# One DVE instruction per tile in the loop over x: the comparison and the product of four tiles, split

## The chip, the cores and the metric

The kernel runs on one core of one Trainium2 chip. The time is device microseconds of one launch, as the median of several runs. The profile is one further execution of the same program, recorded by the hardware profiler.

## The reference

Two graph layers over 6250 nodes with 256 features and 106250 edges, sorted by target node. Each is followed by a residual sum and a layer norm. Only the first layer matters for the change:

```python
src = node_in[edge_src]
s0, s1 = src[:, :64], src[:, 64:].reshape(-1, 64, 3)
a0, a1 = edge_attr[:, 0:1], edge_attr[:, 1:4]
out0 = alpha * ((s0 * a0) @ w_00_0 + inv_sqrt3 * einsum('eim,em,io->eo', s1, a1, w_11_0))
out1 = alpha * (einsum('ei,io,em->eom', s0, w_01_1, a1) + einsum('eim,io->eom', s1 * a0[:, :, None], w_10_1))
messages = concatenate([out0, out1.reshape(-1, 192)], axis=1) * msg_rad
agg = segment_sum(messages, edge_dst, num_segments=6250) / 4.0
```

`msg_rad` is one number per edge from a small network on `edge_attr_10`. The second layer gathers the new node rows twice, in both directions of the edges, sums them with edge weights, and passes them through gates.

## The kernel before, in words

Edges are taken in tiles of P = 128, one edge per partition. Four tiles (U = 4) are a group, or step; four groups (R = 4) are a round. There are 928 tiles, 232 groups and ROUNDS = 58 rounds. Nodes lie in 49 blocks of 128, and each pair of tiles belongs to one block. The list of tiles is padded: the records behind the last real edge are zero, so each of their edges gathers row 0 of x.

The stages follow each other: the small network and the sorted list, the loop over x (first layer), the node stage, a loop that scatters weighted rows to DRAM, a loop that gathers the rows of the new nodes (second layer), and the gates. The order of the work is written out by hand for each engine, with semaphores between them.

In the loop over x the engines do this for group g = R*i + r:

- POOL (`gathers`, L521) issues four indirect DMAs, each of which gathers 128 rows of x into one tile of `rows_buf`. A slot of `rows_buf` is used again by the fourth group after, so POOL waits for that group's index (`idx`) and for PE's use of the slot (`sums`).
- DVE compares the local node number of every edge with a row of 0 to 127: `onehot`, 4 x 128 elements in a partition (L1169). Both operands lie in SBUF. It signals `s_flags`. Then it waits for the rows to land (`got`), writes the index of the group four ahead (L1137), multiplies the 192 last features of each edge by its three attributes: `prod`, 4 x 192 elements (L1176, both operands in SBUF); adds one finished PSUM bank to `acc` (L1150, one operand in PSUM); makes part of `msg` (L1183, both in SBUF); sums `prod` over the three (L1186, one input), which signals `hot`; and adds the second bank (L1150). At the start of each round it loads the block numbers from SBUF and shifts the next round's node numbers (L1145).
- ACT makes the other part of `msg` from the landed rows (L614, nine instructions) and `onehot_w`, the comparison scaled by an attribute (L619, four instructions, after `s_flags`), and signals `scaled`.
- PE waits for `hot` and `scaled`, and sums the group into two PSUM banks (L784, L786), eight matmuls, the last of which signals `sums`.

DVE keeps its own order with a chain of counts on one semaphore: `own.step` adds one increment, `own.settle` waits for all so far, and `own.loop(i, n)` says that a trip of the loop makes n of them. The semaphores `s_flags`, `hot`, `idx` and `added` each count what the other engines, or DVE's additions, wait for.

Of the kernel before, what the change touches and what calls it, by code (L numbers as in the profile page):

```python
# [5 lines left out]
P = 128  # L6
N, E, D, MUL = 6250, 106250, 256, 64
# [22 lines left out]
U = 4  # L30
R = 4
UT = U * R
# [3 lines left out]
DIN, SLOC, SW = 0, 1, 2  # L36
# [15 lines left out]
ALU = mybir.AluOpType  # L52
# [37 lines left out]
def build(nc, x, src_t, dst_t, attr_t, iw_t, ow_t, emb, w_big, fc1, fc2,  # L90
          gamma, beta, w_in_t, b_in, w_out_t, b_out, w_x2i, b_x2i, w_h2h, out):
    with ExitStack() as ctx:
        def sb(name, shape, dt=F32):
            return ctx.enter_context(nc.sbuf_tensor(name, shape, dt))

        def sem(name):
            return ctx.enter_context(nc.semaphore(name))
# [12 lines left out]
        onehot = sb("onehot", [P, 2, U, P])  # L110
        onehot_w = sb("onehot_w", [P, 2, U, P])
        prod = sb("prod", [P, U, MUL, 3])
        srt = sb("srt", [P, T + UT, FD])
# [15 lines left out]
        iota_row = sb("iota_row", [P, P])  # L129
# [108 lines left out]
        s_pass, s_flags = sem("s_pass"), sem("s_flags")  # L238
# [752 lines left out]
        def _(dve):  # L991
            own = Chain(dve, s_dve)
            V = nc.vector
# [137 lines left out]
            def load_blocks(place, n):  # L1131
                regs = block_regs[:n]
                dve.load(regs, block_dst[0:1, bass.ds(place, n)])
                return [dve.snap(r, min_val=0, max_val=NB - 1) for r in regs]

            def put_index(k, r, t):
                V.tensor_copy(idx_stage[:, r, :], srt[:, t, DIN]).then_inc(k["idx"], 1)  # L1137
# [4 lines left out]
            def in_block(i):  # L1142
                loc = srt[:, bass.ds(UT * i, UT), SLOC].rearrange("p (q j) -> p q j", j=2)
                minus = base_row[:, bass.ds(2 * R * i, 2 * R)].unsqueeze(2).to_broadcast([P, 2 * R, 2])
                own.step(V.tensor_tensor(loc, loc, minus, ALU.add))  # L1145

            def add0(blk, pair, count):
                to = acc[:, bass.ds(blk * AD, 2 * D)]
                dve.wait_ge(k0["added"], count)
                V.tensor_tensor(to, to, ps[pair][:, :], ALU.add).then_inc(k0["added"], 1)  # L1150
# [7 lines left out]
            own.ordered(V.memset(acc[:, 0:ACT_ZERO], 0.0))  # L1158
            dve.wait_ge(s_zero_acc, 1)
            with dve.Fori(0, ROUNDS) as i:  # L1160
                own.loop(i, R + 1)
                own.settle()
                blocks = load_blocks(2 * R * i, 2 * R)
                dve.wait_ge(s_pairs, i + 2)
                in_block(i + 1)
                for r in range(R):
                    g, t = rows_buf[:, U * r:U * r + U, :], bass.ds(UT * i + U * r, U)
                    dve.wait_ge(k0["sums"], R * i + r + R - 1)
                    V.tensor_tensor(onehot[:, r % 2, :, :], srt[:, t, SLOC:SLOC + 1].to_broadcast([P, U, P]),  # L1169
                                    iota_row[:, :].unsqueeze(1).to_broadcast([P, U, P]), ALU.is_equal  # L1170
                                    ).then_inc(s_flags, 1)
                    dve.wait_ge(k0["got"][r], 16 * U * (i + 1))
                    put_index(k0, r, bass.ds(UT * i + UT + U * r, U))
                    s1 = g[:, :, MUL:D].rearrange("p u (i m) -> p u i m", m=3)
                    dve.wait_ge(k0["hot"], R * i + r + 1)
                    own.step(V.tensor_tensor(prod[:, :, :, :], s1,  # L1176
                                             srt[:, t, SW + 1:SW + 4].unsqueeze(2).to_broadcast([P, U, MUL, 3]),
                                             ALU.mult))
                    n = 2 * r
                    add0(blocks[n], (n - 4) % (2 * R), LAG + 2 * R * i + n)  # L1180
                    own.settle()
                    last = srt[:, bass.ds(UT * i + U * r + U - 1, 1), SW + 1:SW + 4].rearrange("p a m -> p (a m)")
                    V.tensor_tensor(msg[:, r % 2, U - 1, 0:3 * MUL].rearrange("p (m i) -> p m i", m=3),  # L1183
                                    rows_buf[:, U * r + U - 1, 0:MUL].unsqueeze(1).to_broadcast([P, 3, MUL]),
                                    last.unsqueeze(2).to_broadcast([P, 3, MUL]), ALU.mult)
                    V.tensor_reduce(msg[:, r % 2, :, 3 * MUL:D], prod[:, :, :, :], mybir.AxisListType.X, ALU.add  # L1186
                                    ).then_inc(k0["hot"], 1)
                    add0(blocks[n + 1], (n - 3) % (2 * R), LAG + 2 * R * i + n + 1)
                own.end(ROUNDS)
# [391 lines left out]
```

## Time and profile before

| | |
|---|---|
| median of 3 runs | 4440.09 us (4437.15 to 4444.98) |
| the profiled execution | 4445.15 us |
| its span, first to last instruction | 4443.4 us |
| busy share | PE 74%, POOL 68%, DVE 63%, PE weight load 54%, ACT 40% |
| POOL gathers of x (L521) | 928, 947.5 us busy, mean 1021 ns |
| DVE comparison (L1169) | 232, 159.3 us busy, mean 686 ns |
| DVE product (L1176) | 232, 222.5 us busy, mean 959 ns |

The engines work side by side, so their shares don't add up. A matmul's end is modelled. POOL's busy time of an indirect DMA is that of its issue; the rows land later, on the DMA engines. Idle time is listed with the instruction behind it, and with what ended it.

### The profile page before, as it was taken

The page shows a single profiled execution, that of the slowest core. Times are in us where ns is not written, and L with a number is a line of the kernel's source. Part 1 is how long each engine was busy: PE and PEld are TensorE (multiplying, and loading weights), DVE is VectorE, ACT ScalarE, POOL GpSimd, SP SyncE. Part 2 cuts the span into 40 slices and gives each one's busy share as a digit, 9 for nine tenths or more (in the row PEclk, how much of TensorE's full clock was granted, in tenths as well). Part 3 has the DMA queues.
Part 4 walks back from the last instruction along what each step waited for, and adds up shares of the span by engine and source line. Part 5 has one row for each costly group of instructions (what it writes and reads, how often), then busy time and mean ns, then how long its engine had stood idle before and what let it go on. Part 6 is the DMA issues. An engine that isn't in the chain of part 4 may idle for free.

```text
span 4443.4 us, 70764 instructions
## 1 busy us (share of the span) xinstructions
PE 3279.8 (74%) x12521; PEld 2393.3 (54%) x12522; DVE 2802.5 (63%) x5991; ACT 1778.0 (40%) x5411; POOL 3039.0 (68%) x3056
## 2 busy tenths in 40 slices
PE   8856777776776687666666666588888888887798
PEld 3345555555555576444455444376767775444432
DVE  7477777777777555555555555466666665444367
ACT  7266666666666323333333333322222222222233
POOL 6567777777777217777777777777777777666611
PEclk9989999999999898888778888799999999888788
DMA  2144443333335772222222222387778776545854
GB/s 87 42 97 107 107 106 101 99 99 99 99 99 92 148 253 102 103 102 103 103 102 102 103 102 103 127 245 243 241 234 242 236 240 183 153 149 149 115 156 145
DMA packets 385093, 612.63 MB, mean 138 GB/s; under 512 B 180498, under 2 KB 206844, under 8 KB 384796
## 3 DMA queue, kind: packets, MB, share of 16 engines
q0 software_dynamic: 133632, 366.51, 29.4%
q1 hardware_dynamic: 251420, 245.67, 18.3%
q8 instruction: 14, 0.23, 0.0%
q14 instruction: 27, 0.22, 0.0%
HBM read 419.54 MB, written 192.40 MB: 138 GB/s over the span
## 4 chain that ended last, share of the span: by engine, by line
PE 33%; DMA 20%; issue 17%; DVE 13%; ACT 6%; POOL 6%; DVEq 3%; ACTq 1%; POOLq 0%; SPq 0%
DMA edge_rows<-rows_buf,idx_out 7%; DMA rows_buf<-in_x,idx_stage 7%; PE ps L909 5%; PE ps L784 5%; PE ps L938 4%; PE ps L786 4%; PE ps L849 4%; DMA rows_buf<-x_rows,idx_stage 4%; PE ps L919 4%; POOL msg L472 2%; POOL rows_buf L521 2%; DMA msg<-edge_rows 2%; PE ps L809 2%; DVE msg L1293 2%; ACT msg L614 2%
## 5 line engine op out<-in xcount | busy, mean ns | idle before, releaser
L521 POOL DMA_INDIRECT rows_buf<-x_rows,idx_stage x928 | 985.5, 1062 | 375.5 <-issue 218.6
L521 POOL DMA_INDIRECT rows_buf<-in_x,idx_stage x928 | 947.5, 1021 | 322.9 <-issue 234.0
L555 POOL DMA_INDIRECT edge_rows<-rows_buf,idx_out x928 | 914.1, 985 | 301.8 <-issue 202.2
L784 PE MATMUL ps<-rows_buf,onehot_w 128*128 128x256 f32 x1856 | 583.9, 397 | 406.0 <-ACT onehot_w L619 186.1
L645 ACT ACTIVATE rows_buf<-ps,srt 128x257 f32<-128x257 f32 x928 | 399.1, 476 | 794.5 <-PE ps L849 522.9
L614 ACT ACTIVATE msg<-rows_buf,srt 128x64 f32<-128x64 f32 x2088 | 523.9, 334 | 452.4 <-DMA rows_buf<-in_x,idx_stage 448.6
L909 PE MATMUL ps<-rows_buf,onehot_w 128*128 128x257 f32 x1856 | 511.5, 424 | 240.8 <-ACT onehot_w L675 155.2
L784 PEld LDWEIGHTS ps<-rows_buf,onehot_w 128*128 128x128 f32 x1856 | 338.6, 192 | 535.3 <-DVE acc L1150 457.0
L675 ACT ACTIVATE onehot_w<-onehot,srt 128x128 f32<-128x128 f32 x928 | 296.5, 390 | 786.2 <-DVE onehot L1409 739.5
L849 PE MATMUL ps<-acc,onehot 128*128 x1856 | 566.5, 460 | 4.2 <-ACT rows_buf L645 4.2
L909 PEld LDWEIGHTS ps<-rows_buf,onehot_w 128*128 128x128 f32 x1856 | 375.2, 209 | 347.3 <-DVE acc L1399 169.8
L786 PE MATMUL ps<-msg,onehot 128*128 128x256 f32 x1856 | 558.1, 383 | 0.0
L834 PE MATMUL ps<-ident,loc_stage 128*128 128x128 f32 x928 | 181.6, 329 | 411.5 <-DVE loc_stage L1284 411.3
L849 PEld LDWEIGHTS ps<-acc,onehot 128*128 128x128 f32 x1856 | 417.7, 237 | 71.2 <-issue 5.0
L919 PE MATMUL ps<-msg,wbig 128*128 128x257 f32 x1856 | 442.4, 388 | 1.4 <-DVE acc L1404 1.1
L919 PEld LDWEIGHTS ps<-msg,wbig 128*128 128x128 f32 x1856 | 362.3, 196 | 60.8 <-DVE acc L1404 4.5
L834 PEld LDWEIGHTS ps<-ident,loc_stage 128*128 128x128 f32 x928 | 121.1, 163 | 505.9 <-DVE loc_stage L1284 496.1
L786 PEld LDWEIGHTS ps<-msg,onehot 128*128 128x128 f32 x1856 | 357.6, 193 | 50.9
L1150 DVE TENSOR_TENSOR acc<-acc,ps 128x512 f32 x468 | 317.9, 679 | 6.8 <-PE ps L786 6.4
L1322 DVE COPY rows_buf<-srt 128x4 f32 (+1 forms) x232 | 41.2, 178 | 430.4 <-DMA edge_rows<-rows_buf,idx_out 430.4
L619 ACT ACTIVATE onehot_w<-onehot,srt 128x128 f32<-128x128 f32 x928 | 292.9, 386 | 5.8 <-DVE onehot L1169 5.8
L1137 DVE CAST idx_stage<-srt 128x4 int32 (+1 forms) x472 | 85.2, 182 | 320.5 <-DMA rows_buf<-in_x,idx_stage 267.0
(244 smaller groups left out, 4459.1 us busy)
## 6 DMA issues: line engine op xcount, KB each, us to landing
msg<-edge_rows SPq DMA_DIRECT2D x232, 516.0 KB, 4.4
edge_rows<-prod SPq DMA_DIRECT2D x104, 258.0 KB, 8.2
gate_parts<-msg SPq DMA_DIRECT2D x49, 512.0 KB, 3.5
srt<-gate_parts SPq DMA_DIRECT2D x49, 512.0 KB, 3.3
rows_buf<-in_x,idx_stage POOLq DMA_INDIRECT x928, 2.8
edge_rows<-rows_buf,idx_out POOLq DMA_INDIRECT x928, 2.5
rows_buf<-x_rows,idx_stage POOLq DMA_INDIRECT x928
srt<-rec_list SPq DMA_DIRECT2D x464, 8.0 KB
```

The lines of the kernel that those rows point to most:

```text
L521: pool.indirect_dma_start(out=rows_buf[:, U * r + u, 0:width], out_offset=None, in_=table, in_offset=bass.IndirectOffsetOnAxis(ap=idx_stag ...
L555: pool.indirect_dma_start(out=rows_dram, out_offset=bass.IndirectOffsetOnAxis(ap=idx_out[:, r, u:u + 1], axis=0), in_=rows_buf[:, U * r + ...
L614: nc.scalar.activation(msg[:, r % 2, u, MUL * m:MUL * m + MUL], rows_buf[:, U * r + u, 0:MUL], ACT.Copy, scale=cm)
L645: nc.scalar.activation(rows_buf[:, U * r + u, 0:XD], ps[2 + u][:, 0:XD], ACT.Copy, scale=w).then_inc(o["ready"], 1)
L675: ins = nc.scalar.activation(onehot_w[:, r % 2, u, :], onehot[:, r % 2, u, :], ACT.Copy, scale=w)
L784: pe.matmul(bank[:, 0:D], onehot_w[:, r % 2, u, :], rows_buf[:, U * r + u, 0:D], start=u % 2 == 0, stop=False, skip_group_check=True)
L786: ins = pe.matmul(bank[:, D:2 * D], onehot[:, r % 2, u, :], msg[:, r % 2, u, :], start=False, stop=u % 2 == 1, skip_group_check=True)
L834: ins = pe.transpose(ps[r % 2][:, P * u:P * u + P], loc_stage[:, r % 2, u:u + 1].to_broadcast([P, P]), ident[:, :])
L849: pe.matmul(ps[2 + u][:, 0:XD], onehot[:, r % 2, u, :], acc[:, bass.ds(AD * blocks[2 * r + u // 2], XD)], start=True, stop=True).then_inc( ...
L909: ins = pe.matmul(bank[:, 0:XD], onehot_w[:, r % 2, u, :], rows_buf[:, U * r + u, 0:XD], start=u % 2 == 0, stop=u % 2 == 1, skip_group_che ...
L919: ins = pe.matmul(bank[:, 0:XD], hot_out[:, n % 2, u, :], out_ring[n % 3][:, XR * u:XR * u + XD], start=u % 2 == 0, stop=u % 2 == 1, skip_ ...
L1150: V.tensor_tensor(to, to, ps[pair][:, :], ALU.add).then_inc(k0["added"], 1)
```

## The change

The comparison L1169 and the product L1176, each one instruction over the four tiles of a group, become four instructions over one tile each. The comparison signals `s_flags` once, with its fourth instruction. Each product adds one to DVE's own chain, so a round makes R * U + 1 increments and not R + 1. The values are the same.

```diff
-                own.loop(i, R + 1)
+                own.loop(i, R * U + 1)
...
-                    V.tensor_tensor(onehot[:, r % 2, :, :], srt[:, t, SLOC:SLOC + 1].to_broadcast([P, U, P]),
-                                    iota_row[:, :].unsqueeze(1).to_broadcast([P, U, P]), ALU.is_equal
-                                    ).then_inc(s_flags, 1)
+                    for u in range(U):
+                        one = bass.ds(UT * i + U * r + u, 1)
+                        ins = V.tensor_tensor(onehot[:, r % 2, u:u + 1, :],
+                                              srt[:, one, SLOC:SLOC + 1].to_broadcast([P, 1, P]),
+                                              iota_row[:, :].unsqueeze(1), ALU.is_equal)
+                    ins.then_inc(s_flags, 1)
...
-                    own.step(V.tensor_tensor(prod[:, :, :, :], s1,
-                                             srt[:, t, SW + 1:SW + 4].unsqueeze(2).to_broadcast([P, U, MUL, 3]),
-                                             ALU.mult))
+                    for u in range(U):
+                        one = bass.ds(UT * i + U * r + u, 1)
+                        own.step(V.tensor_tensor(prod[:, u:u + 1, :, :], s1[:, u:u + 1],
+                                                 srt[:, one, SW + 1:SW + 4].unsqueeze(2).to_broadcast([P, 1, MUL, 3]),
+                                                 ALU.mult))
```

## Rows read from the trace of the kernel before

**Rows 1.** The page: busy us, share of the span and instructions of each engine.

```profile
PE 3279.8 (74%) x12521; PEld 2393.3 (54%) x12522; DVE 2802.5 (63%) x5991; ACT 1778.0 (40%) x5411; POOL 3039.0 (68%) x3056
```

**Rows 2.** Groups of DVE by shape: count, busy us, mean ns, idle us before.

```profile
L1176 DVE TENSOR_TENSOR prod<-rows_buf,srt 128x768 f32<-128x768 f32 x232 | 222.5, 959 | 4.8
...
L1183 DVE TENSOR_TENSOR msg<-rows_buf,srt 128x192 f32<-128x192 f32 x232 | 81.6, 352 | 0.0
```

**Rows 3.** The line L1169: ns least/median/most, first and last start in us.

```profile
L1169 DVE TENSOR_TENSOR onehot<-srt,iota_row x232: 678/685/694, 247.2 to 1483.5; 128x512 f32<-128x512 f32 x116
```

**Rows 4.** Timeline, one step: start us, duration us, engine, line, count, idle before.

```profile
799.90 0.69 DVE L1169 TENSOR_TENSOR onehot<-srt,iota_row 128x512 f32<-128x512 f32 x1
800.03 1.37 POOL L521 DMA_INDIRECT rows_buf<-in_x,idx_stage  x1 [0.30 <-issue]
...
801.71 0.95 POOL L521 DMA_INDIRECT rows_buf<-in_x,idx_stage  x1 [0.30 <-issue]
...
801.86 0.96 DVE L1176 TENSOR_TENSOR prod<-rows_buf,srt 128x768 f32<-128x768 f32 x1
...
802.74 0.68 DVE L1150 TENSOR_TENSOR acc<-acc,ps 128x512 f32 x1
...
802.96 0.95 POOL L521 DMA_INDIRECT rows_buf<-in_x,idx_stage  x1 [0.30 <-issue]
...
803.33 0.35 DVE L1183 TENSOR_TENSOR msg<-rows_buf,srt 128x192 f32<-128x192 f32 x1
803.60 0.95 DVE L1186 TENSOR_REDUCE msg<-prod 128x256 f32<-128x768 f32 x1
803.87 1.26 ACT L619 ACTIVATE onehot_w<-onehot,srt 128x128 f32<-128x128 f32 x4
...
804.47 0.68 DVE L1150 TENSOR_TENSOR acc<-acc,ps 128x512 f32 x1
805.06 0.69 DVE L1169 TENSOR_TENSOR onehot<-srt,iota_row 128x512 f32<-128x512 f32 x1
...
805.46 1.11 POOL L521 DMA_INDIRECT rows_buf<-in_x,idx_stage  x1 [0.30 <-issue]
...
808.49 0.59 PE L786 MATMUL ps<-msg,onehot 128*128 128x256 f32 x2
```

**Rows 5.** The line L521 from 260 to 1398 us: durations, and landing of its DMAs.

```profile
L521 POOL DMA_INDIRECT rows_buf<-in_x,idx_stage x858: 942/946/1382, 260.1 to 1397.7; - x172
...
DMA to landing us min/median/max: 2.7/2.8/3.8
```

**Rows 6.** Groups of POOL from 260 to 1398 us.

```profile
L521 POOL DMA_INDIRECT rows_buf<-in_x,idx_stage x858 | 877.5, 1023 | 261.4 <-issue 214.1 <-PE ps L786 46.9 <-DVE idx_stage L1137 0.3
```

**Rows 7.** Timeline, a gather that starts under L1176.

```profile
1199.79 0.96 DVE L1176 TENSOR_TENSOR prod<-rows_buf,srt 128x768 f32<-128x768 f32 x1
1200.43 1.13 POOL L521 DMA_INDIRECT rows_buf<-in_x,idx_stage  x1 [0.30 <-issue]
```

**Rows 8.** The line L614 from 1000 to 1300 us: ACT's register operations.

```profile
L614 ACTq FUSED_REGOPS  x506: 46/52/69, 1003.2 to 1300.0; - x169
```

**Rows 9.** Groups of DVE by shape, 260 to 1398 us.

```profile
L1137 DVE CAST idx_stage<-srt 128x4 int32 x215 | 39.4, 183 | 234.9 <-DMA rows_buf<-in_x,idx_stage 234.9
```

**Rows 10.** Timeline of DVE, the first step of a round.

```profile
1008.59 0.17 DVE L1137 CAST idx_stage<-srt 128x4 int32 x1 [0.83 <-DMA rows_buf<-in_x,idx_stage]
```

**Rows 11.** Timeline of the last loop: a gather beside two DVE instructions in a row.

```profile
3773.97 0.75 DVE L1436 SCALAR_TENSOR_TENSOR msg<-v_out,msg 128x512 f32<-128x512 f32 x1
3774.09 1.46 POOL L521 DMA_INDIRECT rows_buf<-x_rows,idx_stage  x1 [0.30 <-issue]
3774.64 0.42 DVE L1438 TENSOR_TENSOR msg<-msg,bn_b 128x256 f32<-128x256 f32 x1
```

**Rows 12.** The line L521 from 1400 to 1500 us.

```profile
L521 POOL DMA_INDIRECT rows_buf<-in_x,idx_stage x52: 942/946/1598, 1398.9 to 1473.9; - x52
...
DMA to landing us min/median/max: 3.6/9.1/14.8
```

## The prediction, made before the change was run

> **What bounds the kernel now.** I read the page's engine table, then its costliest groups, then one step of the loop over x in order of time, then the waits and groups of that loop.
>
> The page has PE at 74%, POOL at 68% and DVE at 63% of the span [rows 1]; no engine stands out, because the kernel is a row of stages with different limits. The edited lines L1169 and L1176 run only in the loop over x, 232 times each [rows 2, 3]; L1169 first starts at 247.2 and last at 1483.5 us [rows 3]. So only this stage counts, and everything behind it waits for its end.
>
> In one step of that loop [rows 4] POOL starts a gather, is busy for 0.95 us, pauses 0.30 us and starts the next. Over the steady stretch, which I take as 260 to 1398 us, its 858 pauses sum to 261.4 us, 0.305 us each [rows 6]: the pause is its own and nobody's wait. A gather needs the slot that PE left four groups before. The group whose rows DVE and ACT take up near 801.7 us is summed at 809.08 us (808.49 + 0.59); the gather of 800.03 us opens the next group, that of 805.46 the one behind it, so at 5.4 us a group the slot is refilled near 816 us. POOL is never held by a consumer. The stage is bound by POOL's issue of gathers.
>
> The gathers are not all equal. The shortest and the median take 942 and 946 ns, the longest 1382 ns [rows 5], the mean is 1023 ns [rows 6]. The long ones stand at one place: a gather that starts while DVE's L1169 or L1176 runs. The gather of 800.03 us takes 1.37 us; L1169 still had 0.56 us to go (799.90 + 0.69 - 800.03), and the gather is 0.42 us over 0.95. At 805.46 us 0.29 us remained and the excess is 0.16 [rows 4]. At 1200.43 us L1176 had 0.32 us left and the gather took 0.18 us extra [rows 7]. So the excess is the rest of the DVE instruction less 0.13 us: shortly after its start the gather needs something that DVE holds until near its instruction's end. A gather that starts 0.15 us ahead of L1176 (801.71) and one that begins under L1150, whose second operand is in PSUM (802.96), take 0.95 us [rows 4]. What holds it is thus a comparison or product of two SBUF operands already running.
>
> The Trainium skill (SBUF — State Buffer, Who interferes with whom) says that a DVE instruction with two SBUF inputs contends with a GpSimd instruction that reads SBUF, the second to issue being blocked until the first ends. The trace agrees for POOL behind DVE. The same section infers that such an instruction leaves descriptor generation alone; by that the change would gain nothing, and the gathers of [rows 4, 7] speak against it.
>
> **Before, as a sum.** A gather is 0.946 + 0.305 = 1.251 us unhindered, a step 5.00 us. The excess is 4 x (1.023 - 0.946) = 0.31 us, so a step is 5.31 us. It also follows from the ends: 857 intervals in 1397.7 - 260.1 us are 1.327 us each [rows 5].
>
> **What the change does to DVE.** Three more comparisons and three more products a step. Starts are closer than durations, as an instruction begins 0.08 to 0.09 us before the one ahead ends: L1183 with 192 elements takes 0.35 us and L1186 starts 0.26 us after it; 512 elements (L1150 to L1169) 0.68 and 0.59; 768 (L1176 to L1150) 0.96 and 0.88 [rows 4]. The slope is (0.959 - 0.352) / 576 = 1.05 ns per element [rows 2], so of the 0.26 us some 0.20 is elements and 0.065 us is the price of one more instruction. A product slice is 0.35 us long, starting every 0.265 us; a comparison slice of 128 elements is 0.35 - 64 x 0.00105 = 0.285 us, every 0.20 us. Each edit adds 3 x 0.065 = 0.195 us, 0.39 us in all.
>
> The bounds of the extra instruction: below, nothing, if the overlap swallows it; above, whole durations with no overlap, 4 x 0.285 - 0.69 = 0.45 and 4 x 0.35 - 0.96 = 0.45 us, 0.90 us a step. I take 0.39, because the pairs of [rows 4] that follow each other at once all overlap and the slices have no wait between them. Each slice needs its own register operation for the moving tile address; ACT's L614, which steps through tiles in the same way, has one of 46 to 69 ns per instruction [rows 8], less than a slice; if it doubles, a comparison slice starts every 0.25 us, inside the upper bound.
>
> The Trainium skill (VectorE: DVE Perf Modes, The TRN2 errata) puts an fp32 tensor_tensor at N + 151 cycles at 0.96 GHz and advises tiles of 512 elements or more, since each instruction pays the fixed part. The durations of [rows 2] agree (192 elements: 357 ns by it, 352 here), but the starts show that about half of that part is overlapped. An estimate from the page alone, 6 x 157 ns, is 0.94 us a step.
>
> What hides the 0.39 us: DVE idles 234.9 us before 215 L1137 [rows 9], 1.09 us of the 5.31, so its own work is 4.22 us. It becomes 4.61 us against a POOL step near 5.09, with 0.48 us to spare. In the step that starts a round the idle time is 0.83 us [rows 10]; less 0.39 and the 0.22 that POOL gives up, 0.22 is left. Of the 0.39, the comparison's half lies in that idle time. The product's half delays what leads to PE: L1186 ends at 804.55 us and would end at 804.75; PE waits for ACT's L619 as well, whose four instructions end at 805.13 [rows 4]. ACT hides it, and were it not hidden, the slot slack of some 7 us would. The own-order semaphore gets 17 increments a round in place of 5, on instructions that run anyway; no wait is added. The comparisons still signal once, after the last; ACT's use is more than 3 us later.
>
> **What the change does to POOL.** The wait of a gather ends at the end of a slice, if it is let in between two of them. That is the step all hangs on. The row nearest to it is in the last loop: L1436 (3773.97 to 3774.72 us) is followed by L1438 at 3774.64, both with two SBUF operands and no wait between them. The gather of 3774.09 us takes 1.46 us, 0.51 us over; the rest of L1436 is 0.63 us, less 0.12. Had it waited for L1438's end too, the excess would be 0.84 us. POOL got in at the seam [rows 11].
>
> So a gather is hindered only if it starts inside a slice. A start 0.15 us ahead of the instruction escapes, one 0.13 us behind its start is caught [rows 4]; I take 0.05 us behind as the first caught, an estimate between the two. A slice of 0.285 us then catches starts over 0.285 - 0.05 - 0.13 = 0.11 us, 0.18 us for a product slice or L1183, and 0.51 and 0.79 us for the undivided instructions. With starts spread evenly over a 1.25 us cadence the excess per step is window squared / (2 x 1.25): before 0.10 + 0.25 + 0.01 = 0.36 us (measured 0.31), after 4 x 0.005 + 4 x 0.013 + 0.013 = 0.085 us. The two trains are locked in phase, so the true value may be 0 or as much as 0.11 + 0.18 = 0.29 us. I take 0.085, a step of 5.09 us.
>
> **The sum.** From about 1398 us on another limit rules: gathers land after 9.1 us in the median, up to 14.8, against 2.8 before [rows 5, 12]. These 52 gathers (13 steps) are bound by the DMA queue and give nothing; the queue starts and ends earlier by what came before. 218 of the 232 steps gain 5.31 - 5.09 = 0.22 us: 48 us. The first fill and the last drain of DVE cost some 0.4 us more. The profiled execution of 4445.15 us (span 4443.40, 1.75 us around it) becomes 4397 us; its median of 4440.09 us, which is 5 us lower, becomes 4392 us. What follows the stage is unchanged work.
>
> **The rivals.**
> - Slices dear, DVE becomes the bound. At 0.90 us more, DVE's step is 5.12 us, with reaction to the landing (0.13 us) up to 5.25, over POOL's 5.09. Gain 218 x (5.31 - 5.19) = 26 us: 4414 us. For it: small instructions pay a fixed part [rows 2]; against it: the overlaps of [rows 4]. It decides from 0.87 us a step.
> - No gap at the seams, slower: DVE holds what POOL needs from the first slice to the end of the fourth. The holds grow from 0.69 to 3 x 0.20 + 0.285 = 0.885 us and from 0.96 to 3 x 0.265 + 0.35 = 1.15 us; windows 0.71 and 0.97 us, excess 0.20 + 0.38 + 0.01 = 0.59 against 0.36 us: 218 x 0.23 = +50 us, 4490 us. It turns slower as soon as a gather passes over two seams. For it: four instructions of one kind are closer than any pair in the trace; against it: [rows 11].
> - Nothing, 4440 us: the long gathers only coincide with DVE's, through a shared cause such as the landing. Against it is the constant 0.13 us.
> - The phases lock where no slice meets a gather: 218 x 0.31 = 67 us, 4373 us.
>
> **How the numbers follow.** Forecast 0.72, dear slices 0.12, seams closed 0.07, nothing 0.05, all stalls gone 0.04. About 0.2% (9 us) is what a measurement of this kernel can tell from no change. Of the dear slices 0.02 fall within it, and of nothing 0.04, with 0.01 slower: faster 0.86, same 0.06, slower 0.08. The forecast's own range, with stalls of 0.03 to 0.16 us, is 4379 to 4408 us. The range that leaves out the closed seams and part of the two ends is 4377 to 4414 us.
>
> **What would show it.** After: 928 comparisons near 285 ns and 928 products near 352, starts 0.20 and 0.265 us apart; the mean gather of the loop near 967 ns, its maximum near 1.13 us in the steady stretch; idle time before L1137 near 0.5 us a step; the second stage beginning some 48 us earlier; the tail as long as before. A longest gather over 1.5 us would mean closed seams; L1137 with no idle time, a DVE bound; pauses of POOL over 0.3 us, a slot or index that comes late. Any of these makes the prediction wrong.

## The result, and the profile after

The changed kernel takes 4364.93 us (median of 4 runs, 4360.9 to 4366.94), the kernel before beside it 4441.1 us. The ratio is 0.9833, 95% interval 0.9819 to 0.9847: 76 us faster. The forecast was 48 us faster, 4392 us with a range of 4377 to 4414. The direction was right, the time lies below the range.

The profiled execution of after has a span of 4359.2 us, 84.2 less than before. That is 8 us more than the medians differ: it was the shortest of its four runs (4360.9), and that of before the longest (4444.98). Three lines of POOL cut it into stages. First after, then before (ns least/median/most of one; first and last start in us; x_rows are the new nodes' rows of the last loop):

```profile
L521 POOL DMA_INDIRECT rows_buf<-in_x,idx_stage x928: 942/946/1526, 233.9 to 1435.5; - x186
L521 POOL DMA_INDIRECT rows_buf<-x_rows,idx_stage x928: 940/946/1461, 2817.6 to 4139.7; - x186
L555 POOL DMA_INDIRECT edge_rows<-rows_buf,idx_out x928: 967/971/1687, 1618.2 to 2813.9; - x186
```

```profile
L521 POOL DMA_INDIRECT rows_buf<-in_x,idx_stage x928: 942/946/1598, 233.3 to 1473.9; - x186
L521 POOL DMA_INDIRECT rows_buf<-x_rows,idx_stage x928: 940/946/1464, 2856.0 to 4213.4; - x186
L555 POOL DMA_INDIRECT edge_rows<-rows_buf,idx_out x928: 967/971/1709, 1657.0 to 2852.3; - x186
```

- To the first scatter (loop over x and node stage): 1657.0 to 1618.2, a gain of 38.8 us.
- Scatter loop, first scatter to first gather of new rows: 1199.0 and 1199.4 us, nothing.
- Last loop, first to last gather: 4213.4 - 2856.0 = 1357.4 and 4139.7 - 2817.6 = 1322.1 us, a gain of 35.3 us in code that the change doesn't touch.
- From the start of the last gather to the end of the span: 230.0 and 219.5 us, a gain of 10.5 us.

Inside the loop over x, 260 to 1350 us of after (the rows that answer to [rows 2, 3, 6, 9]; count, busy us, mean ns, idle us before):

```profile
L1181 DVE TENSOR_TENSOR prod<-rows_buf,srt 128x192 f32<-128x192 f32 x852 | 249.1, 355 | 5.1
L1171 DVE TENSOR_TENSOR onehot<-srt,iota_row 128x128 f32<-128x128 f32 x854 | 191.5, 287 | 4.0
L1137 DVE CAST idx_stage<-srt 128x4 int32 x213 | 39.7, 186 | 103.3 <-DMA rows_buf<-in_x,idx_stage 100.4
```

```profile
L521 POOL DMA_INDIRECT rows_buf<-in_x,idx_stage x852 | 831.1, 975 | 259.5 <-issue 253.7 <-PE ps L786 5.8
```

A comparison slice takes 287 ns, a product slice 355. DVE's idle time is 103.3 / 213 = 0.48 us a step, where [rows 9] give 1.09. POOL's pause is still 0.305 us. The mean gather fell from 1023 ns [rows 6] to 975, so a step is 4 x (0.975 + 0.305) = 5.12 us, 0.19 less. One step of after, to be laid beside [rows 4]:

```profile
800.26 1.17 DVE L1181 TENSOR_TENSOR prod<-rows_buf,srt 128x192 f32<-128x192 f32 x4
...
800.91 1.06 POOL L521 DMA_INDIRECT rows_buf<-in_x,idx_stage  x1 [0.30 <-issue]
...
803.53 0.94 POOL L521 DMA_INDIRECT rows_buf<-in_x,idx_stage  x1 [0.30 <-issue]
...
803.66 0.89 DVE L1171 TENSOR_TENSOR onehot<-srt,iota_row 128x128 f32<-128x128 f32 x4
...
804.78 0.94 POOL L521 DMA_INDIRECT rows_buf<-in_x,idx_stage  x1 [0.30 <-issue]
```

The gather of 800.91 starts 0.65 us into the four products. 0.52 us of them are still to come, and it is held 0.11 us: it was let in between two slices. The comparison now runs from 803.66 to 804.55, between two gather starts (803.53, 804.78), and no gather starts under it. Before, one did. That is the second surprise.

In what follows, the stall of a gather is its time over 946 ns, the stall per step 4 x (mean - 946), and which DVE instruction held it is worked out from all gathers and DVE instructions of the steady stretch (856 gathers), as [rows 4] show for one. A gather is counted under an instruction if it starts between 0.03 us behind its start and 0.12 us ahead of its end. "First scatter" is the start of the first L555 and tells how long the loop over x took. All kernels of the table are explained below.

| kernel | median us (before beside it) | ratio, 95% | first scatter us | stall us a step | held under comparison / product, us (gathers) |
|---|---|---|---|---|---|
| before | | | 1657.0 | 0.305 | 51.9 (159) / 13.9 (60) |
| after | 4364.9 (4441.1) | 0.9819 to 0.9847 | 1618.2 | 0.119 | 2.2 (6) / 19.7 (194) |
| pad44 | 4409.4 (4445.3) | 0.9901 to 0.9951 | 1658.9 | 0.306 | |
| after_pad20 | 4396.0 (4445.3) | 0.9866 to 0.9926 | 1620.2 | 0.124 | |
| pad64 | 4433.0 (4438.9) | 0.9975 to 0.9994 | 1658.2 | 0.305 | |
| cmp_only | 4400.8 (4445.3) | 0.9878 to 0.9939 | 1636.6 | 0.198 | 4.6 (160) / 37.9 (213) |
| prod_only | 4389.4 (4445.3) | 0.9844 to 0.9904 | 1619.7 | 0.134 | 1.5 (7) / 16.1 (177) |
| delay | 4434.0 (4438.9) | 0.9975 to 0.9997 | 1668.1 | 0.351 | 61.2 (160) / 14.2 (64) |
| delay2 | 4399.0 (4438.3) | 0.9895 to 0.9928 | 1631.5 | 0.191 | 0.3 (1) / 40.3 (213) |
| halves | 4413.5 (4436.1) | 0.9928 to 0.9962 | 1652.8 | 0.273 | 24.4 (153) / 33.8 (191) |
| ts_cmp | 4366.8 (4436.1) | 0.9822 to 0.9855 | 1618.0 | 0.113 | 0.1 (5) / 19.5 (189) |
| ts_whole | 4399.1 (4438.9) | 0.9885 to 0.9918 | 1629.1 | 0.180 | 3.0 (161) / 35.8 (212) |
| prod8 | 4407.6 (4438.9) | 0.9911 to 0.9945 | 1626.1 | 0.168 | 13.2 (113) / 7.1 (119) |
| last_split | 4419.3 (4436.1) | 0.9940 to 0.9971 | 1617.1 | 0.117 | as after |
| part_split | 4376.6 (4438.3) | 0.9842 to 0.9874 | 1616.2 | 0.115 | as after |

### The profile page after: what moved, and what is told of

Same layout as the page of the kernel before. It is cut to its first block, busy times and chain, and to the rows that moved or that the text cites. A ratio compares the mean times of both kernels' runs of the same rounds, so it can differ in the third digit from the quotient of the medians.

```text
span 4359.2 us, 73316 instructions
## 1 busy us (share of the span) xinstructions
PE 3263.3 (75%) x12521; PEld 2386.3 (55%) x12522; DVE 2900.2 (67%) x7383; ACT 1777.7 (41%) x5411; POOL 2971.3 (68%) x3056
## 4 chain that ended last, share of the span: by engine, by line
PE 26%; issue 21%; POOL 17%; DMA 15%; DVE 12%; ACT 4%; DVEq 3%; ACTq 1%; POOLq 1%; SPq 0%
POOL rows_buf L521 13%; DMA edge_rows<-rows_buf,idx_out 8%; PE ps L909 5%; PE ps L938 4%; PE ps L849 4%; PE ps L919 4%; DMA msg<-edge_rows 3%; POOL msg L472 2%; DMA rows_buf<-x_rows,idx_stage 2%; PE ps L809 2%; DMA rows_buf<-in_x,idx_stage 2%; PE ps L834 2%; ACT rows_buf L645 2%; DVE msg L1298 1%; POOL edge_rows L555 1%
## 5 line engine op out<-in xcount | busy, mean ns | idle before, releaser
L521 POOL DMA_INDIRECT rows_buf<-x_rows,idx_stage x928 | 957.7, 1032 | 368.1 <-issue 219.7
L521 POOL DMA_INDIRECT rows_buf<-in_x,idx_stage x928 | 907.3, 978 | 324.1 <-issue 275.2
L555 POOL DMA_INDIRECT edge_rows<-rows_buf,idx_out x928 | 914.3, 985 | 301.8 <-issue 200.6
L614 ACT ACTIVATE msg<-rows_buf,srt 128x64 f32<-128x64 f32 x2088 | 523.8, 334 | 411.3 <-DMA rows_buf<-in_x,idx_stage 408.1
L849 PE MATMUL ps<-acc,onehot 128*128 x1856 | 576.9, 467 | 3.2 <-ACT rows_buf L645 3.1
L1181 DVE TENSOR_TENSOR prod<-rows_buf,srt 128x192 f32<-128x192 f32 x928 | 271.4, 355 | 5.6
```

Source lines behind the costliest of these rows:

```text
L521: pool.indirect_dma_start(out=rows_buf[:, U * r + u, 0:width], out_offset=None, in_=table, in_offset=bass.IndirectOffsetOnAxis(ap=idx_stag ...
L555: pool.indirect_dma_start(out=rows_dram, out_offset=bass.IndirectOffsetOnAxis(ap=idx_out[:, r, u:u + 1], axis=0), in_=rows_buf[:, U * r + ...
L614: nc.scalar.activation(msg[:, r % 2, u, MUL * m:MUL * m + MUL], rows_buf[:, U * r + u, 0:MUL], ACT.Copy, scale=cm)
L849: pe.matmul(ps[2 + u][:, 0:XD], onehot[:, r % 2, u, :], acc[:, bass.ds(AD * blocks[2 * r + u // 2], XD)], start=True, stop=True).then_inc( ...
```

## The experiments

### Why did the last loop gain 35 us?

**pad44** puts 44 instructions into the branch that is not taken, ahead of everything else that DVE does in loops:

```diff
             with dve.If(unsorted > 0):
                 chain = Chain(dve, s_dve_branch)
+                for _ in range(44):
+                    dve.sem_inc(s_pass, 1)
```

> The kernel before, with 44 more instructions in DVE's program, placed in the branch for an unsorted list, ahead of the loop over x; the branch isn't taken, so none of them runs. It puts all of DVE's later instructions as far back as the change puts those behind its loop. Theory P (place of the instructions): the changed kernel was 84 us shorter in its profile, of which the loop over x gave 39 and the last loop and the gates 46, although their code is the same; the branch back and the load of block numbers that open a round while the gates' first part is made were 232 and 1054 ns before and 135 and 601 ns after, so where DVE's instructions stand decides it. P expects the loop over x as before (first scatter near 1657 us), those two times at 135 and 601 ns, and the time 36 to 46 us shorter: about 4400 us. Rival T (the last loop locks its phase by when it is reached, or by what the loop over x leaves): 4440 us, 232 and 1054 ns.

It takes 4409 us, 36 less than before (33 by the ratio, with an interval from 22 to 44), with not one executed instruction changed. Its stages:

```profile
L521 POOL DMA_INDIRECT rows_buf<-in_x,idx_stage x928: 942/946/1452, 234.0 to 1477.9; - x186
L521 POOL DMA_INDIRECT rows_buf<-x_rows,idx_stage x928: 940/946/1462, 2860.5 to 4180.9; - x186
L555 POOL DMA_INDIRECT edge_rows<-rows_buf,idx_out x928: 967/971/1770, 1658.9 to 2856.8; - x186
```

The loop over x is as before. The last loop takes 4180.9 - 2860.5 = 1320.4 us, near after's 1322.1 and not before's 1357.4. The load of the block numbers (`TENSOR_LOAD`) that opens a round, from 3850 to 4100 us, in before, after and pad44:

```profile
L1133 DVEq TENSOR_LOAD <-block_dst x9: 1012/1045/1062, 3863.9 to 4082.4; - x9
```

```profile
L1133 DVEq TENSOR_LOAD <-block_dst x10: 595/600/611, 3855.2 to 4090.6; - x10
```

```profile
L1135 DVEq TENSOR_LOAD <-block_dst x9: 602/605/616, 3870.4 to 4080.6; - x9
```

Theory P holds, rival T is out: the place of DVE's instructions costs or saves 35 us here. Of the 76 us of the changed kernel, some 36 are thus the place of its code, and some 40 its stage.

**after_pad20** is the changed kernel with 20 such instructions.

> The changed kernel, with 20 more instructions in the branch that isn't taken, so that DVE's instructions behind the loop over x stand 64 further back than before and not 44. Theory P, if places matter in blocks that divide 64 instructions: the round's opening goes back to 232 and 1054 ns, the last loop and the gates are as slow as before, and only the loop over x keeps its gain: about 4401 us. If P holds with another block size, some other value between 4355 and 4405 us, with the opening's times telling which. Rival T: 4365 us, as the changed kernel.

4396 us. The loop over x keeps its gain, and the load that opens a round is slow again:

```profile
L1135 DVEq TENSOR_LOAD <-block_dst x9: 1014/1034/1041, 3872.7 to 4091.2; - x9
```

Divided at the start of its 609th gather, the last loop (to the end of its last gather) has two parts of 831.5 and 514.1 us; before 842.5 and 515.7, after 824.4 and 498.6, pad44 822.8 and 498.5. The second part went back, the first only in half.

**pad64** is the kernel before with 64 of them.

> The kernel before with 64 instructions in the branch that isn't taken, so that the code behind the loop over x stands where it did with after_pad20. Theory P: loop over x as before (scatter near 1657 us), the last loop as in after_pad20 (831 and 514 us in its two parts, against 843 and 516 before and 824 and 499 with 44), so the time is 4430 us, 5 to 15 us under before. Rival (the last loop depends on what the loop over x leaves or when it is reached): the parts take 843 and 516 us.

4433 us as expected, but the parts take 842.6 and 512.2 us: the second is after_pad20's, the first is before's. So the second part follows the place alone in all kernels with unchanged code in the last loop (a slow opening gives 512 to 516 us, a quick one 497 to 500). For the first part the place is not the whole: two kernels with the same place behind the loop over x, pad64 and after_pad20, differ by 11 us.

The traces show where these times lie. The first 608 gathers of the last loop in before, then in after (count, busy us, mean ns, idle us before):

```profile
L521 POOL DMA_INDIRECT rows_buf<-x_rows,idx_stage x608 | 654.4, 1076 | 190.6 <-issue 144.0 <-DVE idx_stage L1137 37.2 <-PE ps L909 9.5
```

```profile
L521 POOL DMA_INDIRECT rows_buf<-x_rows,idx_stage x608 | 635.1, 1045 | 191.7 <-issue 145.4 <-DVE idx_stage L1137 36.0 <-PE ps L909 10.4
```

The pauses are alike and the gathers are not: 19 us less, where the part is 18 us shorter. pad44 has 634.2 us, after_pad20 642.7, pad64 653.9. In all thirteen kernels with unchanged code in this loop, the first part less its stalls is 762 to 764 us. So the place works here through the mechanism of the loop over x: DVE's instructions shift against the gathers, and these are held for longer or shorter, nearly all under the two comparisons of this loop (79.0 us in before, 59.8 in after). The 11 us between pad64 and after_pad20 are such holds too; what else sets the phase there is open. In the second part stalls fall from 28.4 to 19.9 us and POOL's pauses above 0.305 us from 87.5 to 78.8, which is the 17 us of that part.

What the place does to DVE can be seen in part. In the first part each round has one extra pause of 0.10 us between two instructions of DVE's sequencer, and it stands at another instruction in before, cmp_only, prod_only and pad44, worked out from the starts and ends of all sequencer instructions of the loop. At the round's opening it comes with the load of 1.04 us in place of 0.60. The Trainium skill (Runtime: NRT & Kernel Launch, Instruction fetch mechanics) has engines refill their instructions in blocks and calls the cost of a boundary mostly hidden. If the pause is such a boundary, it is not hidden here, as the loop meets it once a round. That it is one was not tried.

### What freed the gathers in the loop over x?

**cmp_only** and **prod_only** each make one half of the change's diff.

> Only the comparison is split, the product stays one instruction (24 more DVE instructions). Before, the gathers that began under the comparison held 54 us of the 70 us of stalls, those under the product 15 us. Theory of the port windows: the comparison's stalls fall to a few us, but nothing keeps gathers off the product, whose window of 0.79 us caught 0.25 us a step if met evenly; excess per step between 0.08 and 0.28 us against 0.305 before and 0.119 after; the first scatter starts 5 to 45 us earlier than before. Rival (stalls belong to the comparison alone): excess 0.07 us, the scatter starts 48 us earlier. The total depends on where the later code comes to stand as well, 4350 to 4440 us.

> Only the product is split, the comparison stays one instruction (20 more DVE instructions). Theory of the port windows: the comparison's window of 0.51 us stays and is met with the phases that now result; excess per step 0.08 to 0.25 us, against 0.305 before: the first scatter starts 10 to 45 us earlier. Rival (the stalls belong to the comparison alone, 54 of 70 us): excess 0.24 us, the scatter starts 14 us earlier.

Both stalls per step lie in their ranges (0.198, 0.134); both rivals, that the stalls belong to the comparison alone, fall. But splitting the products alone brings nearly all of the stage's gain (37.3 of 38.8 us), and what it takes away is the comparison's: the whole comparison, 0.69 us long, meets 7 gathers in place of 159. In prod_only's timeline:

```profile
803.81 0.95 POOL L521 DMA_INDIRECT rows_buf<-in_x,idx_stage  x1 [0.30 <-issue]
803.95 0.68 DVE L1169 TENSOR_TENSOR onehot<-srt,iota_row 128x512 f32<-128x512 f32 x1
805.06 0.95 POOL L521 DMA_INDIRECT rows_buf<-in_x,idx_stage  x1 [0.30 <-issue]
```

It starts 0.14 us behind a gather's start and is over before the next. In [rows 4] it started 0.13 us ahead of one. DVE's step begins with the landing of POOL's last gather, so the comparison always falls at the same place between gathers; the products moved it.

**delay** and **delay2** split nothing and make DVE do more:

```diff
                     own.step(V.tensor_tensor(prod[:, :, :, :], s1,
...
+                    own.step(V.memset(scratch[:, :], 0.0))
```

(`scratch` has 128 elements a partition in delay, 256 in delay2; the round's chain has 2 * R + 1 increments.)

> The kernel before, with nothing split, and a memset of 128 elements into a spare tile put behind each product on DVE (about 0.2 us a step of useless work; the output is unchanged). Theory L (DVE's step is locked to POOL's gathers through the landing, so its phase decides how much of a window is met): the comparison starts 0.2 us later against the gathers, as it did with prod_only, where the undivided comparison met 7 gathers in place of 159. L expects the excess to fall from 0.305 to between 0.12 and 0.20 us a step and the first scatter to start 20 to 40 us earlier, with DVE doing more and no slice anywhere. Rival S (the shorter hold alone makes the gain): excess 0.30 us, scatter near 1657 us.

It missed on both sides: the stall rose to 0.351 us. The memset moved the comparison by 0.085 us only (from the index to the comparison 3.42 us before, 3.51 here, 3.70 in prod_only). A gather that meets it then meets more of it: 61.2 us of stalls and not 51.9. The scatter starts 11 us later; that the whole kernel is still 5 us quicker is the place again, as its last loop's second part takes 500 us and not 516.

> As delay, nothing split, with the spare memset twice as long (256 elements). In delay the memset moved the comparison only 0.085 us further from the landing, and the excess rose from 0.305 to 0.351 us a step; with prod_only it stood 0.28 us further (3.70 us behind the index in place of 3.42) and met 7 gathers in place of 159. This one moves it by 0.22 us. Theory L (the phase decides, and there is a step between 0.1 and 0.3 us): the undivided comparison is met by fewer than 60 gathers, excess 0.10 to 0.22 us a step, first scatter 18 to 44 us earlier than before. Rival S (the comparison's stalls go only when its instruction is short): excess 0.30 us or more, no earlier scatter.

3.64 us from index to comparison, and the whole comparison meets one gather. The stall is 0.191 us a step, the scatter starts 25.5 us earlier. Theory L is shown, rival S is out. One step:

```profile
806.22 0.69 DVE L1170 TENSOR_TENSOR onehot<-srt,iota_row 128x512 f32<-128x512 f32 x1
806.87 0.94 POOL L522 DMA_INDIRECT rows_buf<-in_x,idx_stage  x1 [0.31 <-issue]
...
807.50 0.96 DVE L1177 TENSOR_TENSOR prod<-rows_buf,srt 128x768 f32<-128x768 f32 x1
808.12 1.17 POOL L522 DMA_INDIRECT rows_buf<-in_x,idx_stage  x1 [0.30 <-issue]
```

POOL starts when the comparison is nearly over and isn't held; 0.62 us into the product it is, by 0.22 us. In this phase the product holds 40.3 us; product slices (after) hold 19.7. The changed kernel's 38.8 us is thus two gains: the phase, and short products in a phase where products are met.

**halves** makes two instructions of two tiles, the product in the same way:

```diff
-                    for u in range(U):
-                        one = bass.ds(UT * i + U * r + u, 1)
-                        ins = V.tensor_tensor(onehot[:, r % 2, u:u + 1, :],
+                    for u in range(0, U, 2):
+                        two = bass.ds(UT * i + U * r + u, 2)
+                        ins = V.tensor_tensor(onehot[:, r % 2, u:u + 2, :],
...
```

> The change with two instructions of two tiles each in place of four of one. Theory of the port windows: a half comparison lasts 0.42 us and catches starts over 0.42 - 0.03 - 0.13 = 0.26 us, a half product 0.555 and 0.395 us; met evenly that is 0.05 + 0.125 + 0.01 = 0.19 us of excess a step, between the 0.305 of before and the 0.119 of after; the first scatter near 1633 us (0.09 to 0.26 us a step: 1612 to 1647 us). Rival (the stalls went because the order of DVE's instructions or its total work moved the phase, not because its instructions are short): excess near 0.12 or near 0.30.

0.273 us lies between the rival's two values and just over the theory's own range, and the scatter (1652.8 us) starts later than that range allows. 153 gathers are held under the comparison, about as many as before: the halves move it to 3.56 us behind the index, less than delay2's 3.64, and the even spread understates a locked phase. But each hold is half as long, as the instruction is shorter: 24.4 us over 153 gathers, 0.16 each, where before has 0.33.

**ts_cmp** and **ts_whole** write the comparison slice with one SBUF tensor:

```diff
+                        ins = V.tensor_scalar(onehot[:, r % 2, u, :], iota_row[:, :], srt[:, one, SLOC], None,
+                                              ALU.is_equal)
```

> The changed kernel, with each comparison slice as tensor_scalar: iota_row against the tile's node number as a scalar of the partition, one SBUF tensor and not two; as many DVE instructions as the changed kernel, so all stand at the same places. Theory (it is the second SBUF tensor that holds gathers off): no gather is stalled under the comparison; the rest, under product and msg, stays, excess 0.08 to 0.12 us a step, and the total within 6 us of the changed kernel. Rival (a tensor_scalar in a faster mode holds the port too): shorter slices that still show stalls under them.

> The kernel cmp_only, with each comparison slice as tensor_scalar, one SBUF tensor and a scalar per partition; the product is whole. In cmp_only 160 gathers of the steady stretch began under a comparison slice and were held for 4.6 us in all, some over more than one slice (up to 0.63 us). Theory (the second SBUF tensor holds the port): the same number begin there, and none is held, under 0.5 us in all; the product holds about 38 us as in cmp_only. Rival (any SBUF-reading instruction of that length holds it): 4 to 5 us again.

ts_cmp is as expected but says little, as only 5 gathers began under its comparison. In ts_whole 161 gathers begin under a slice and are held 3.0 us in all, where two SBUF tensors held 160 for 4.6 us. That is neither the theory's number (under 0.5) nor the rival's (4 to 5), but the single gathers decide. Most begin 0.13 us into the first slice with 0.15 us of it to go and are held 0.02 us. Two begin near a slice's start:

```profile
273.48 0.87 DVE L1171 TENSOR_SCALAR onehot<-iota_row,srt 128x128 f32<-128x128 f32 x4
273.73 1.04 POOL L521 DMA_INDIRECT rows_buf<-in_x,idx_stage  x1 [0.30 <-issue]
```

It meets the second slice with 0.231 us to go and is held 0.098; the other one, with 0.218 to go, 0.091. Every hold in ts_whole is the rest of the slice less 0.13 us, within 0.02 us, as with two tensors. So the theory fails: this `tensor_scalar`, with one SBUF tensor and its scalars in SBUF as well, holds a gather in the same way. The 3.0 us in place of 4.6 come from slices that are 3 ns shorter and from three gathers that cmp_only holds 0.14 us and more.

**prod8** halves the product slices again (eight of 96 elements, `own.loop(i, 2 * R * U + 1)`).

```diff
-                        own.step(V.tensor_tensor(prod[:, u:u + 1, :, :], s1[:, u:u + 1],
+                        for h in range(2):
+                            own.step(V.tensor_tensor(prod[:, u:u + 1, 32 * h:32 * h + 32, :],
+                                                     s1[:, u:u + 1, 32 * h:32 * h + 32, :],
...
```

> The changed kernel with each product slice halved again: eight products of 96 elements. In the changed kernel the product slices held 20 of the 25 us of stalls that were left, with 194 gathers beginning under one. A product of 96 elements lasts 0.25 us and its window is 0.09 us in place of 0.19: its stalls fall to 5 to 10 us; DVE's step gets 0.26 us more, with 0.48 us idle to cover it. Excess 0.04 to 0.08 us a step, the first scatter 8 to 16 us earlier than in the changed kernel, 4350 to 4360 us. Rival (DVE becomes the bound at the start of each round, or register operations pace the slices): same time as the changed kernel or slower, and idle time before L1137 near 0.1 us.

The product's stalls fell to 7.1 us (10.3 with the gathers that begin in a slice's first 0.03 us), yet the scatter starts 8 us later than after's. DVE's longer step moved the comparison and L1188 under the gathers (13.2 and 12.3 us). Here also, of 47 gathers that began under the third comparison slice, 17 were held over one more seam, and 7 that began under the first or second were held to the end of the fourth. Elsewhere nearly all were let in at the first seam: in after and prod_only all 375 under product slices, in after and cmp_only 160 of 166 under comparison slices. Four of the other six are in after, all before 280 us, and were held to the end of the fourth slice.

### Can the last loop be had in the same way?

**last_split** splits its two comparisons (for the gathered rows and for the rows sent the other way) as the change does.

```diff
...
-                V.tensor_tensor(hot_out[:, n % 2, :, :], loc.to_broadcast([P, U, P]),
-                                iota_row[:, :].unsqueeze(1).to_broadcast([P, U, P]), ALU.is_equal
-                                ).then_inc(qs["hot"], 1)
+                for u in range(U):
+                    ins = V.tensor_tensor(hot_out[:, n % 2, u:u + 1, :], loc[:, u:u + 1, :].to_broadcast([P, 1, P]),
+                                          iota_row[:, :].unsqueeze(1), ALU.is_equal)
+                ins.then_inc(qs["hot"], 1)
```

> The changed kernel, in which the two comparisons of the last loop (for the gathered rows and for the rows sent in the other direction, 4 x 128 elements each, both operands in SBUF) are split per tile as well. Theory of the port windows: in the last loop of the changed kernel the gathers held 80 us of stalls, 66 of them under these two comparisons; a slice's window is 0.13 us where the whole one's was 0.51, so 66 becomes about 10, DVE has the room, and the kernel takes 45 to 55 us less than the changed one: about 4315 us. Rival (DVE or PE becomes the bound in the last loop, whose DVE step gets 0.2 us more per comparison): the stalls go and POOL waits in their place, less than 20 us gained. DVE's later instructions move again, which by the theory of their place is worth up to 35 us either way.

The stalls went, and the kernel is 54 us slower than the changed one. From 2850 to 3400 us, POOL's waits in last_split, then in after (us in total, times, the longest in us):

```profile
POOL rows_buf L521 <- issue: 97.1, 298, 2.1
POOL rows_buf L521 <- DVE idx_stage L1137: 40.0, 50, 1.9
POOL rows_buf L521 <- PE ps L909: 36.5, 44, 2.4
```

```profile
POOL rows_buf L521 <- issue: 93.5, 307, 0.3
POOL rows_buf L521 <- DVE idx_stage L1137: 24.7, 81, 0.3
POOL rows_buf L521 <- PE ps L909: 6.1, 18, 0.9
```

A wait of 0.3 us is POOL's own pause. Waits of up to 1.9 and 2.4 us are not: POOL now waits for an index that DVE writes late, and for PE. The mean gather of the last loop is 976 ns as in the loop over x, and it helps nobody: in the loop's first part the stalls fall from 60.0 to 11.1 us and POOL's pauses above 0.305 us rise from 6.6 to 91.4. The rival holds. Not all of the 54 us need be the split's: the round's opening is slow in this kernel (1.04 us), a place worth up to 17 us in the second part.

**part_split** splits the 512 elements of L1436 into four.

```diff
-                own.step(V.scalar_tensor_tensor(out=pre, in0=v_out[:, :], scalar=part_sum[c][:, D:XD], in1=pre,
-                                                op0=ALU.mult, op1=ALU.add))
+                for q in range(4):
+                    cols = slice(P * q, P * q + P)
+                    own.step(V.scalar_tensor_tensor(out=pre[:, cols], in0=v_out[:, cols],
+                                                    scalar=part_sum[c][:, D:XD], in1=pre[:, cols],
+                                                    op0=ALU.mult, op1=ALU.add))
...
```

> The changed kernel with the scalar_tensor_tensor of the gates' first part (L1436, 512 elements, two SBUF tensors) in four pieces of 128. In the changed kernel 30 gathers began under it and were held 14 us. If POOL bounds that part of the last loop, 10 us are gained: 4355 us. Rival (the part is bound by DVE and PE, as the pauses of POOL, 79 us over that part, say): the stalls go and the time stays within 5 us of the changed kernel's 4365, or grows by up to 10 us from 0.2 us more on DVE in 48 pieces of its chain.

4377 us. The stalls of the last loop's second part fall from 20 to 9 us, POOL's pauses over 0.305 us rise from 79 to 107, and the part takes 516 us in place of 499, with a quick opening (0.60 us), so that the place of the code does not explain it. That part is not POOL's to speed up.

None of these kernels beats the changed one; ts_cmp equals it.

## Why the prediction was right and where it failed

1. What bounds the stage: right. POOL's pause is 0.305 us before and after, and DVE still idles.
2. The price of an instruction, 0.065 us: right. Slices are 287 and 355 ns against 285 and 352, four products 1.17 us against 1.15. Idle time of 0.48 us a step came out as forecast; the rival of dear slices is out.
3. Seams open: right in the main (held 0.11 us with 0.52 us of products to come); the rival of closed seams is out for product slices. The exceptions, 17 of 47 in prod8 and four in after, show that it isn't a rule. By the latter the longest gather of the steady stretch is 1.48 us, where 1.13 was forecast and 1.5 would have meant closed seams.
4. The size of what remains: mis-sized. 0.085 us a step was forecast from starts spread evenly; it is 0.119. Its parts were wrong in both directions: under comparisons 2.2 us over the stretch in place of some 4, under products 19.7 in place of some 11. That the same method gave 0.36 us for before, near the measured 0.31, was luck: it put 0.10 under the comparison and 0.25 under the product, where 0.24 and 0.06 were measured (51.9 and 13.9 us over 214 steps). The prediction named the phase lock but used it as an uncertainty, when the phase was the larger cause: delay2 gets two thirds of the stage's gain with whole instructions. With 0.6 us of later start the stage gained 38.8 us and not 48.
5. "What follows the stage is unchanged work": this step failed. The work is unchanged and takes 45.4 us less in the profile. 35.3 us of it is the last loop, reproduced by pad44 to 1.7 us with the loop over x as before. The prediction saw gathers held by DVE in the last loop too [rows 11], but put a change of them there at nothing; they fell by 28 us, and POOL's waits by 7.5, because DVE's code had moved. The expected gain of the stage was 9 us too large, and the unforeseen one of 35 put the time out of the range.
6. "The tail as long as before" failed too, by 10.5 us. They go with TensorE's granted clock. The stretch in before, then in after (its bounds and length in us; busy us of PE, weight load, DVE, ACT, POOL; granted clock; share of the DMA engines; GB/s):

```profile
4213.40:4443.40 230.00, 196.23 (x469) 74.48 (x467) 161.48 (x367) 73.63 (x178) 36.38 (x50) 0.84 0.49 148
```

```profile
4139.70:4359.20 219.50, 183.78 (x470) 71.35 (x468) 161.36 (x367) 73.65 (x178) 36.41 (x50) 0.88 0.51 155
```

DVE and ACT do the same in the same time; PE had the lower level (1.2 GHz) for 73 us in before and 52 in after. Over all fifteen kernels, the stretch takes 219 to 222 us with 49 to 58 us at the lower level, and 224 to 232 with 64 to 82. pad44, with after's place and 230.1 us, has 73, so the place does not decide it. What does is open.

## What to carry to other kernels

Where a queue-bound engine's issues are held by another engine's instructions, first lay both trains over each other in the timeline: if one is started by the other's completion, they are locked, and a shift of 0.1 to 0.3 us can cost or win as much as shorter instructions. Look for this in every loop that has such a pair, also in those that the edit doesn't touch. Split such instructions only where nothing waits for the splitting engine in the same step: in the last loop DVE was busy for only two thirds of the time (401.9 of 600 us), and still the splits made POOL wait for its index and for PE. And when an edit adds instructions ahead of a loop, measure it against a kernel with as many instructions that never run: here these alone are worth 36 us.

## What the runs showed of the hardware

- 44 instructions in a branch that is not taken moved this kernel by 0.7% (0.9926, interval 0.9901 to 0.9951). A load of registers that opens a round took 1.04 or 0.60 us by the place of the code.
- A gather held by a DVE instruction goes on 0.13 us before that instruction's recorded end, at the end of a slice too, although the next slice begins 0.08 us before that end.
- The tensor_scalar form of the comparison slice holds a gather by the same 0.13 us rule (ts_whole: 0.231 us to go, held 0.098). The reduction L1186, one SBUF input and 0.95 us long, holds none: in before 215 gathers begin under it, and none is more than 0.01 us over 946 ns.
- Under the product slices of after and prod_only, no gather that starts up to 0.022 us behind a slice's start is held, and every one that starts 0.028 us or more behind it, with over 0.13 us of the slice to go, is. The prediction took 0.05.
